# Whole-row transfers split in two and spread, and a two-chunk lag for the turned keys of the grouped attention

**Profiler page.** How to read it: one execution, slowest core, us unless ns; L and a number is a source line. 1 busy time by engine, 2 the same in 40 slices (tenths; PEclk the granted TensorE clock), 3 DMA queues, 4 the chain that set the end, 5 groups by cost and what they waited for, 6 DMA issues and landing times. The chain is left out here.

```text
span 2976.3 us, 40913 instructions
## 1 busy us (share of the span) xinstructions
PE 2484.6 (83%) x15033; PEld 1566.3 (53%) x15033; DVE 1903.1 (64%) x3282; ACT 1328.9 (45%) x1854; POOL 1053.9 (35%) x673
## 2 busy tenths in 40 slices
PE   3455697995799999999999994768899889989779
PEld 1223485773444444444444432347777777767657
DVE  1131335996788888888888834666766756766533
ACT  0010122451077777777777780334444444444311
POOL 0000001662166767767677680121330231132000
PEclk9767798996599999999999996879999999999979
DMA  6313121557633333433334001010000000000012
GB/s 227 110 46 112 64 85 40 178 196 169 96 52 56 56 59 50 67 57 55 59 53 62 29 23 68 12 51 6 18 23 12 10 22 17 10 17 12 29 36 72
DMA packets 199798, 179.70 MB, mean 60 GB/s; under 512 B 109560, under 2 KB 185895, under 8 KB 196302
## 3 DMA queue, kind: packets, MB, share of 16 engines
q1 hardware_dynamic: 199642, 177.61, 25.5%
HBM read 134.58 MB, written 42.42 MB: 59 GB/s over the span
## 5 line engine op out<-in xcount | busy, mean ns | idle before, releaser
L1260 DVE TENSOR_REDUCE qa_rmax<-qa_pa 128x1 f32<-128x500 f32 x1344 | 822.5, 670 | 151.7 <-PE qa_pa L1162 149.6
L1304 ACT ACTIVATE qa_e<-qa_pb,qa_lnb 125x896 f32<-125x896 f32 x768 | 731.5, 1005 | 227.7 <-PE qa_pb L1194 226.6
L1132 POOL CAST qa_r<-qa_e 125x1792 f16<-125x1792 f32 x384 | 646.2, 1687 | 326.1 <-ACT qa_e L1304 324.7
L1162 PE MATMUL qa_pa<-k_operand,q_operand 48*128 48x500 f32 x1536 | 535.4, 456 | 55.3 <-DMA k_operand<-k_dram 31.6
L1162 PEld LDWEIGHTS qa_pa<-k_operand,q_operand 48*128 48x128 f32 x1536 | 257.5, 196 | 360.0 <-DVE qa_rmax L1260 300.4
L1194 PE MATMUL qa_pb<-q_operand,k_operand 50*125 50x448 f32 x1536 | 398.4, 407 | 13.9 <-DMA q_operand<-qa_rowm 9.5
L1206 PE MATMUL qa_pv<-qa_e,qa_ones 125*32 125x448 f32 x3072 | 369.0, 552 | 0.9 <-POOL qa_r L1132 0.9
L1621 PE MATMUL ga_ps<-ga_w,ga_ctp 128*125 128x512 f32 x1152 | 305.3, 412 | 12.1 <-DVE ga_ctp L1748 11.6
L1596 POOL TENSOR_TENSOR ga_rstd<-ga_var,halfneg 125x4 f32<-125x4 f32 x96 | 96.6, 1007 | 607.3 <-DVE ga_var L1802 607.3
L1621 PEld LDWEIGHTS ga_ps<-ga_w,ga_ctp 128*125 128x125 f32 x1152 | 213.0, 192 | 63.8 <-issue 17.2
L156 POOL TENSOR_TENSOR ln_rstd<-ln_ve,halfneg 128x4 f32<-128x4 f32 x8 | 8.1, 1016 | 644.5 <-DVE ln_ve L145 644.5
(11 more groups left out here) (375 smaller groups left out, 3293.6 us busy)
## 6 DMA issues: line engine op xcount, KB each, us to landing
k_operand<-k_dram SPq DMA_DIRECT2D x192, 187.5 KB, 7.0
k_dram<-kv_kT SPq DMA_DIRECT2D x96, 250.0 KB, 3.5
ctxT<-in_ctxT SPq DMA_DIRECT2D x16, 750.0 KB, 14.2
m0cN<-in_ctx SPq DMA_DIRECT2D x8, 1500.0 KB
m1cN<-in_ctx SPq DMA_DIRECT2D x8, 1500.0 KB
v_dram<-kv_kv SPq DMA_DIRECT2D x24, 500.0 KB
qa_vst<-v_dram SPq DMA_DIRECT2D x16, 750.0 KB
ga_ct<-in_ctxT SPq DMA_DIRECT2D x32, 375.0 KB, 3.2
```

Of the source, the lines that this page charges most:

```text
L1132: pool.tensor_copy(r[:, at:at + 4, :], e[:, at:at + 4, :]).then_inc(sem["qa_rounded"], 1)
L1162: last = pe.matmul(pa[:, SLOTS[n % 3], 0:SEG], qop[p:p + PART, hd % QBUF, at:at + 128], kop[p:p + PART, hd % KBUF, u * SEG:(u + 1) * SEG], ...
L1260: dve.tensor_reduce(rmax[:, h // 2 % 2, t, col:col + 1], pa[:, SLOTS[n % 3], 0:SEG], AX.X, ALU.max)\
L1304: act.activation(e[:, at:at + 2, :], pb[0:CH, bank:bank + 2, 0:TQ], ACT.Exp, bias=lnb[0:CH, :])\
```

**Starting point.**

| | us |
|---|---|
| median of 3 runs | 2980.07 (2978.57 to 2983.44) |
| the profiled execution, its own time | 2978.41 |
| its span | 2976.3 |
| TensorE busy / VectorE busy / ScalarE busy / GpSimd busy | 2484.6 / 1903.1 / 1328.9 / 1053.9 |

**Computes.**

```python
# x: (8, 56, 256), ctx_2048: (8, 1500, 256), mask: (8, 1500)
# layers 0 and 1: the context is keys and values at once
scores = jnp.einsum('bsd,bmd->bsm', hidden, memory) * scale
scores = jnp.where(mask[:, None, :], scores, -1e30)
out = jnp.einsum('bsm,bmd->bsd', softmax(scores), memory)
# layer 2: 16 heads of 16; q, k, v rounded to 8 bits, k and v from all 12000 context rows
k, v = split(cond @ Wkv + bkv); attn = softmax(q @ k.T); attn = round_to_8_bits(attn); out = attn @ v
# layer 3: 16 query heads of 128 on 4 key heads; the context's keys and the 56 own keys
k_ctx = rms_norm((ctx @ wk_ctx).reshape(B, T, 4, 128), k_norm_w)   # x * rsqrt(mean(x*x) + 1e-6) * w
v_ctx = (ctx @ wv_ctx).reshape(B, T, 4, 128)
k_full, v_full = concat([k_ctx, k]), concat([v_ctx, v])
out = softmax(q @ k_full.T * scale + causal_mask) @ v_full @ wo
```

**Patch.**

- Every transfer of 125 partitions becomes two, of partitions 0 to 111 and 112 to 124: the context rows of both memory attentions, the stores of the values and their loads in the quantised attention.
- In the context rows, partition p now holds four neighbouring rows of each third (one run of 4 KB) instead of every 125th row (runs of 1 KB); the exponentials are written in the matching order.
- Of the transposed context only the first pair is issued in the first stage; the second is issued in the norm stage, the third and fourth between the loads of context rows. TensorE waits for the mask just ahead of the mask's first product and not ahead of all scores.
- In the grouped attention the keys are turned two chunks behind, with three banks for the made keys and three buffers for the scaled ones. The small operation that turned the sum of squares into mean plus epsilon goes: epsilon is a 129th column of each head, and the factor is in the norm's weight. The scores against the own keys are made in two parts (units 0 and 1, then the other six) in different banks, at other places in TensorE's order; the last two chunks of values and the first two units of scores are ordered anew.

```diff
...
+LONG = 112
+def load_context(core, sp, t):
+    for b in range(2 * t, 2 * t + 2):
+        for k in range(KC):
+            sp.dma_start(core.cT[:, k, b * M:(b + 1) * M],
+                         core.dram["ctxT"][k * 128:(k + 1) * 128, b * M:(b + 1) * M]).then_inc(core.cT_loaded[t], 16)
 def stage_start(core):
...
-            for b in range(B):
-                for k in range(KC):
-                    sp.dma_start(core.cT[:, k, b * M:(b + 1) * M],
-                                 dram["ctxT"][k * 128:(k + 1) * 128, b * M:(b + 1) * M])\
-                      .then_inc(core.cT_loaded[b // 2], 16)
+            load_context(core, sp, 0)
             sp.wait_ge(loaded.sem, loaded.at(16 * (B + 2)))
...
+        @block.sync
+        def _(sp):
+            if first:
+                load_context(core, sp, 1)
...
         def _(dve):
...
                     sp.wait_ge(sig["ma_read"].sem, sig["ma_read"].at((b - 4) // 2 + 1))
-                sp.dma_start(cN[:, b % 4, :, :], dram["ctx"][b].rearrange("(c p) d -> p c d", p=CH))\
-                  .then_inc(core.cN_loaded[b % 4].sem, 16)
+                src = dram["ctx"][b].rearrange("(n p c) d -> p n (c d)", n=NB, p=CH)
+                dst = cN[:, b % 4, :, :].rearrange("p (n c) d -> p n (c d)", n=NB)
+                for p in (slice(0, LONG), slice(LONG, CH)):
+                    sp.dma_start(dst[p], src[p]).then_inc(core.cN_loaded[b % 4].sem, 16)
+                if first and b in (1, 3):
+                    load_context(core, sp, 2 + b // 2)
...
                     act.wait_ge(sig["ma_turned"].sem, sig["ma_turned"].at(NB * (t - 1)))
-                act.activation(probs[:, t % 2, :].rearrange("p (n w) -> p n w", n=NB), ps[:, t % 2, :, 0:W],
+                act.activation(probs[:, t % 2, :].rearrange("q (n c p) -> q n c p", n=NB, p=CH),
+                               ps[:, t % 2, :, 0:W].rearrange("q n (p c) -> q n c p", p=CH),
                                ACT.Exp, bias=nmax[:, t:t + 1], scale=scale,
...
         def _(pe):
             def scores(t):
-                if t == 0:
-                    pe.wait_ge(sig["mask_ready"].sem, sig["mask_ready"].at(2))
                 if t >= 2:
...
                                       start=(k == 0), stop=False)
+                    if t == 0 and n == 0:
+                        pe.wait_ge(sig["mask_ready"].sem, sig["mask_ready"].at(2))
                     for j in range(2):
...
                 if q >= 2:
-                    sp.wait_ge(stored_v[q % 2].sem, stored_v[q % 2].at(16 * (q // 2)))
-                sp.dma_start(dram["v_rows"][:, q * QC:(q + 1) * QC, :], kv[:, q % 2, :, D:2 * D])\
-                  .then_inc(stored_v[q % 2].sem, 16)
+                    sp.wait_ge(stored_v[q % 2].sem, stored_v[q % 2].at(32 * (q // 2)))
+                for p in (slice(0, LONG), slice(LONG, CH)):
+                    sp.dma_start(dram["v_rows"][p, q * QC:(q + 1) * QC, :], kv[p, q % 2, :, D:2 * D])\
+                      .then_inc(stored_v[q % 2].sem, 16)
                 if q == 3:
...
                     n = NC2 // 2
-                    sp.dma_start(vst[0:CH, j, :, :], dram["v_rows"][:, j * n:(j + 1) * n, 32 * pair:32 * pair + 32])\
-                      .then_inc(vload[j], 16)
+                    for p in (slice(0, LONG), slice(LONG, CH)):
+                        sp.dma_start(vst[p, j, :, :], dram["v_rows"][p, j * n:(j + 1) * n, 32 * pair:32 * pair + 32])\
+                          .then_inc(vload[j], 16)
             def aux_rows(h):
...
         Ko = sb("Ko", [128, 2, KG, S], F32R)
-        kf = sb("kf", [128, 2, KG, CH], F32)
+        kf = core.hT[:, :, 0:KG * CH].rearrange("p c (h n) -> p c h n", n=CH)
         V = sb("V", [CH, NCH + 1, KW], F32)
         ss = sb("ss", [CH, 2, KG], F32)
-        var = sb("var", [CH, 2, KG], F32)
         rstd = sb("rstd", [CH, 2, KG], F32)
-        kn = sb("kn", [CH, 2, KG, HDG], F32)
+        kn = sb("kn", [CH, 3, KG, HDG + 1], F32)
         sq = kn
...
         block = st.enter_context(nc.Block())
-        own_s = ps[0:PAIR, 0, 3, 0:UNITS * S]
+        own_s = lambda u, n: ps[0:PAIR, int(u < 2), 3, u * S:(u + n) * S]
         own_t = lambda i, n: ps[0:S, 1, 3, 2 * PAIR + i * PAIR:2 * PAIR + (i + n) * PAIR]
...
         def keys_at(part, c):
...
+        def k_bank(c):
+            return ps[0:CH, int(c % 3 == 2), 3 if c % 3 == 1 else 0, :]
         def v_bank(c):
-            return ps[0:CH, c % 2, 1, :] if c < NCH - 2 else ps[0:CH, 1, 3, :]
+            return ps[0:CH, c % 2, 1, :]
...
             def body(b, last_batch):
                 for c in range(NCH):
-                    wait(pool, "ga_var", NCH * b + c + 1)
-                    pool.tensor_tensor(rstd[:, c % 2, :], var[:, c % 2, :], core.halfneg[0:CH, 0:KG], ALU.pow)\
+                    wait(pool, "ga_summed", NCH * b + c + 1)
+                    pool.tensor_tensor(rstd[:, c % 2, :], ss[:, c % 2, :], core.halfneg[0:CH, 0:KG], ALU.pow)\
                         .then_inc(sem["ga_rstd"], 1)
...
         def _(pe):
             pe.wait_ge(sem["ga_loaded"], 64)
-            pe.wait_ge(sem["ga_const"], 6)
+            pe.wait_ge(sem["ga_const"], 8)
             def make(b, c, i):
...
                 wait(pe, "ga_ct_lo", 4 * b + c // CB + 1)
-                if c < 2:
-                    wait(pe, "ga_probs_dve", 2 * (UNITS * b - 2 + c) + 1 + i)
-                if i == 1 and c == NCH - 2:
-                    wait(pe, "ga_o_out", KG * b)
-                wait(pe, ("ga_normed", "ga_v_out")[i], n if i == 1 and c == NCH - 1 else n - 1)
-                bank = v_bank(c) if i else ps[0:CH, c % 2, 0, :]
+                if i == 1:
+                    if c < 2:
+                        wait(pe, "ga_probs_dve", 2 * (UNITS * b - 2 + c) + 2)
+                    wait(pe, "ga_v_out", n - 1)
+                else:
+                    if c == 1:
+                        wait(pe, "ga_exped", 2 * UNITS * b)
+                    elif c < 3:
+                        wait(pe, "ga_probs_dve", 2 * (UNITS * b - 2 + c // 2) + 1)
+                    wait(pe, "ga_normed", n - 2)
+                bank = v_bank(c) if i else k_bank(c)
                 for k in range(KC):
...
                 for h in range(KG):
-                    last = pe.transpose(ps[:, c % 2, 2, h * 128:h * 128 + CH], kn[:, c % 2, h, :],
+                    last = pe.transpose(ps[:, c % 2, 2, h * 128:h * 128 + CH], kn[:, c % 3, h, 0:HDG],
                                         core.ident[0:CH, 0:CH])
...
             def pair_of_heads(x, u):
...
-            def own_scores(b):
-                wait(pe, "ga_own", 2 * (b + 1))
-                wait(pe, "ga_exped", 2 * UNITS * b)
-                for j in range(2):
-                    pe.matmul(ps[0:PAIR, 0, 3, j * 4 * S:(j + 1) * 4 * S], same[:, :],
-                              later[:, :, :].rearrange("p u n -> p (u n)"), start=(j == 0), stop=False)
-                for u in range(UNITS):
+            def own_scores(b, first, count):
+                if first == 0:
+                    wait(pe, "ga_own", 2 * (b + 1))
+                    wait(pe, "ga_o_out", KG * b)
+                else:
+                    wait(pe, "ga_exped", 2 * UNITS * b)
+                for u in range(first, first + count, 4):
+                    n = min(4, first + count - u)
+                    pe.matmul(own_s(u, n), same[:, :], later[:, 0:n, :].rearrange("p u n -> p (u n)"),
+                              start=(u == first), stop=False)
+                for u in range(first, first + count):
                     for x, y in PASSES:
-                        last = pe.matmul(ps[0:PAIR, 0, 3, u * S:(u + 1) * S], pair_of_heads(x, u), Ko[:, y, u // 2, :],
-                                         start=False, stop=(u == UNITS - 1 and (x, y) == PASSES[-1]))
+                        last = pe.matmul(own_s(u, 1), pair_of_heads(x, u), Ko[:, y, u // 2, :],
+                                         start=False, stop=(u == first + count - 1 and (x, y) == PASSES[-1]))
                 last.then_inc(sem["ga_own_scored"], 1)
-            def scores(b, u):
+            def scores(b, u, banks=range(NB)):
                 m = UNITS * b + u
-                for n in range(NB):
+                for n in banks:
                     if u >= 2:
...
                     else:
-                        wait(pe, "ga_v_out", NCH * (b + 1) - 2)
+                        wait(pe, "ga_v_out", NCH * (b + 1) - 1 + u if n else NCH * b)
                         wait(pe, "ga_k_lo", NCH * b + 4 * (n + 1))
...
                     make(b, c, 0)
-                    if c < NCH - 2:
+                    if c < NCH - 3:
                         make(b, c, 1)
-                    if c == 6:
-                        own_scores(b)
-                    turn_keys(b, c - 1)
+                    if c >= 2:
+                        turn_keys(b, c - 2)
+                make(b, NCH - 3, 1)
+                turn_keys(b, NCH - 2)
+                make(b, NCH - 2, 1)
```

(79 more changed lines are left out.)

**Estimate beforehand.** It took the memory attentions to be bound by context-row loads on about a third of the DMA engines, the grouped attention by TensorE. Terms: 90 + 16 + 10 + 38 = 154 us off, so 2826 us, range 2790 to 2865.

**Outcome.** Faster: a run takes 6.9% less time than it did.

The changed kernel takes 2779.39 us (2775.16 to 2785.17) against 2980.17 us before: 0.9311 of the time, with a 95% interval of 0.9293 to 0.9329.

A forecast was written before the change was run, and what follows sets the result against it.

The forecast's parts named there:

- the forecast sum of 154 us: Whole kernel: 90 us of waits, 16 of earlier start, 10 of key-stage stores and 38 of grouped attention go.
- The split: Memory attentions: nearly all DMA engines work, 96 us of waiting go, less about 6 for copies: minus 90 us.
- the rival: Context rows: the new layout's longer runs make transfers fast; named with the experiments, no chance given.
- the earlier start: First stage: fewer loads bring the first norm forward some 10 us, the mask no longer queues, another 6 us.
- the mask's wait: Start of the kernel: the mask no longer queues behind 12.3 MB of loads, 6 us.
- the idle stretch at the key stage's end: Key stage: TensorE nearly idle for 20 us while stores drain; balanced stores should take 10 us off.
- the term of 38 us: Grouped attention: less waiting for scaled keys, and about 1 us back at each sequence's end, minus 38 us.
- The lag: Grouped attention: turning keys two chunks behind removes most of TensorE's 44.1 us wait for scaled keys.
- the changed end: Grouped attention: the changed end of a sequence gives about 1 us each back.

**Why the prediction was right and wrong.**

The main cause of the outcome: more than half of the 200.8 us comes from splitting transfers of 125 partitions, which for the context rows had kept a third of the DMA engines at work. Undoing the split of the context rows alone, in the changed kernel, gave back 89 us (2868.6 us), undoing that of the values alone 34 us (2813.6 us). Another 69 us come from the grouped attention, and there the forecast of 38 us failed. Of the 47 us by which the forecast sum of 154 us fell short, 31 lie there and 18 in the keys and values of the quantised attention; the memory attentions brought 3 us more than forecast, and 6 us were lost in stages that the forecast left alone.

**The split: right.** The forecast read the share of 0.34 at 112 GB/s as a third of the engines, and took 96 us of TensorE's waits away in the two memory attentions. With the rows whole the share was 0.32, with the split 1.03; the rival, runs of 4 KB in place of 1 KB, was worth about 6 us of the total once the transfers were split. The Trainium skill, "DMA: Bandwidth & Descriptors", section "Why a DMA increments its semaphore by 16 and not by 1", says that such a transfer runs on the largest number of engines up to 16 that divides the slowest dimension of both its sides. An estimate by that rule: 125 partitions use 5 engines, 112 use 16 and 13 use 13; the measured 0.34 and 1.03 agree (5 of 16 is 0.31).

**The two memory attentions: right in sum, by luck in the parts.** Forecast were 106 us with the earlier start, measured 109.0. The start was right: the first scores of the first attention were done 16.3 us earlier, and 16 had been forecast. A pair of sequences was to land in 9 us, taken from the rate of the transposed context; at 228 GB/s its 3.1 MB take 13. In the first attention, where the DMA engines are fully busy with the transposed context as well, TensorE still waited 13.0 us for rows, so 53.4 and not 61 us went. In the second, 55.6 and not 45 us went. Some 44 us of that are the wait for rows (48.1 to 4.0 us). Another 7 us are the clock, which no longer fell behind the waits: the granted clock was 0.73 there before, a mixture of 1.2 and 2.4 GHz, and 1.00 for most of the stage after. The four blocks of context products took 30.0 us before and 22.8 after; the third of them, before and after:

```profile
279.64 7.43 PE L302 MATMUL m1po<-m1cN,m1probsT 125*64 125x256 f32 x48 [12.17 <-DMA m1cN<-in_ctx]
```

```profile
187.16 5.40 PE L319 MATMUL m1po<-m1cN,m1probsT 125*64 125x256 f32 x48 [1.57 <-DMA m1cN<-in_ctx]
```

And 3 us are the mask's wait, which the forecast had counted in the first attention only. That the slower blocks are the clock's doing was shown in the kernel before by filling the waits with products of no use: every block then took 5.35 in place of 7.3 to 7.9 us, though the kernel got slower by the fillings' length. The Trainium skill, "TensorE: Matmul & The Clock Gate", Part 1, calls the throttled state the default, which activity releases; these runs agree.

**The keys and values of the quantised attention: right in direction, wrong in place.** The forecast took 10 us off the idle stretch at the key stage's end, where stores drain. That stretch kept its length (37.5 to 36.6 us). The gain lay inside the loop, 13.5 us, where ScalarE had waited 17.4 us for its buffer's store and TensorE 8.4 us for ScalarE, and in the loads of values at the head of the quantised attention, 13.9 us; for neither had anything been forecast. With the values' transfers whole again both came back (20.3 and 13.1 us). What share of the DMA engines a whole transfer of values keeps at work was not read alone.

**The grouped attention: the step that failed is the term of 38 us.** It was put together from the wait for scaled keys, of which two chunks of lag were to remove most (30 of the 44.1 us, for the sum to come out), and about 1 us for the changed end of each of eight sequences. The stage gained 69 us. Both parts were sized wrongly. The lag is worth 12 us of the total: with keys turned one chunk behind and all else changed the kernel took 2791.8 us, and the wait was 20.1 us against 10.2 with the lag. The changed end is worth far more than 8 us. Keeping one chunk of values and the scores against the own keys until the last keys of a sequence are made, alone, in the kernel before, brought 22 us (2960.2 us in all). Leaving out the small operation, which the forecast did not price, gave some 6 us.

The wait for scaled keys did fall by 38.6 us (48.8 to 10.2), as much as the forecast sum, but that is luck: undoing the lag brings back only 10 us of it, and the stage got shorter by a further 31 us. What the forecast did not see is a chain that runs through the other engines from the last made keys of a sequence to the first turn of probabilities. It took 13.3 to 15.1 us in every kernel, while TensorE's own work in it ranged from 8.4 to 13.4 us; which of its steps could be shortened was not tried. So a sequence ends sooner by about as much as its last keys are made sooner, and the new order does this, as it puts work that the chain does not need behind those keys. The changed kernel has its last keys 8.2 us sooner in each of eight sequences, 66 us in all; 3.3 us of the 8.2 are the lag's. TensorE now stands idle for 1.7 us of the chain's 15.1 us (4.1 of 14.6 us before), so there is little room left to hide more work in it. TensorE's busy time in the stage also fell, by 22 us for as many products at a granted clock of 0.99 in place of 0.97, but that is not a cause by itself. Filling the waits with products of no use raised the clock to 0.99 and took 17 us off the busy time, and the stage gained 2 us. Moving values that already lay behind the last keys took 14 us off the busy time, and the kernel gained nothing (2984.1 us, 1.0001 of before). Both leave the last keys where they were.

**What stays open.** Lag, small operation and held-back work give 40 to 43 of the 69 us, each measured with the others absent or present. The other 26 to 29 us were not shared out by a run. If the parts add up, some 9 of them lie ahead of the last keys and some 14 behind the first turn of probabilities: from there to the next sequence's loop the two kernels with the new order take 50 to 51 us, and every kernel made from the one before about 52. TensorE waits there for turned probabilities 8 times (6.6 us) in place of 12 to 16 (11.3 to 16.0 us). Which edit does that was not tried, nor what three banks do by themselves. The gain of the held-back work was not parted between TensorE, VectorE and ScalarE. Nor was the split of the context rows tried without the new order of loads. With rows whole in the changed kernel TensorE waited 61 us for them in the first attention, against 47.5 us before, so part of the 89 us only makes good what that order costs whole transfers.

**To carry to other kernels.**

Look at the DMA share in a stretch where one kind of transfer runs alone: a share far below 1 while an engine waits for it can mean that the shape of the transfer, not the memory, sets its rate. Here 112 + 13 partitions in place of 125 were worth more than all the reordering in the grouped attention. Where a stage ends in a chain through several engines that no load on the busiest one shortens, ask how early its head is issued, and keep independent work until behind it; filling waits inside the chain gained next to nothing here. A wait behind which the clock falls costs more than it lasts if the engine is the bound (7.3 to 7.9 us for a block of 5.35 us), and hardly more if a chain elsewhere sets the time.

**What the runs showed of the hardware unexpectedly.**

Fully busy DMA engines moved very different rates: 381 GB/s at a share of 0.95 for the transposed context in the kernel before (6 to 39 us), but 228 GB/s at 1.03 for context rows in runs of 4 KB after the split, and 201 GB/s at 1.14 in runs of 1 KB. Over 125 partitions whole, runs of 4 KB moved 129 GB/s at 0.32 and runs of 1 KB 112 GB/s at 0.34. What holds the row loads at 228 GB/s was not tried.
